# Linear attention on raw rows with a folded output projection, and all spike steps on one engine

### Which function is being tuned?

```
phi(z) = elu(z) + 1
1: q, k, v = split(LN(x) @ Wqkv.T), 16 heads of 8;  q = phi(q); k = phi(k)
   kv = sum_n k v^T per head;  out = (q kv) / (q . sum_n k + 1e-6)
   x += out @ Wproj.T + bproj
2: y = relu(LN(x) @ Wfc.T)^2 @ Wdown.T
   5 spike steps: mem = 0.9 mem + y - (mem > 1); count mem > 1
   x += count / 5
3: q, k rotated; causal softmax attention (one key beyond the diagonal), 2048 x 2048
   x += attn @ v
4: the same as 2, with the same weights
```

### What does the change do?

In the first attention the raw rows are transposed and multiplied, in plain f32, by centred weights for queries and keys only (both by rows); the factor 1/std goes in as the scale of the exponential and the relu. The accumulation sums keys against scaled raw rows (made on GpSimd) in place of values. Then that sum is transposed, multiplied by the value weights, masked to the heads, and multiplied by the output projection into one 128 x 128 matrix. The denominators come from the queries times the broadcast key sums, summed by head; the divided queries are transposed, and one product per tile with the folded matrix gives the stage's output. All spike jobs count all five levels on VectorE, so signs and counts go. The warm-up is 7 matmuls, not 16. The identity and the small weights are loaded from another queue, and the orders of all engines are set anew.

```diff
-WARM_UP = 16
-ON_DVE = [3, 3, 3, 3, 3, 5, 5, 5, 5, 5, 5]
+WARM_UP = 7
+ON_DVE = [5] * 11
 PLAN: "pe"
-turn-0-0 kv-0-0 turn-0-1 kv-0-1 q-0 kv-1-0 kv-1-1 turn-0-2 q-1 acc-0 turn-0-3 kv-2-0 kv-2-1 q-2 kv-3-0 kv-3-1 acc-1
-q-3 acc-2 acc-3 centre-1 ao-0 centre-2 ao-1 at-0 pr-0 at-1 turn-1-0 ao-2 f1-0-0 turn-1-1 f1-0-1 pr-1 f1-0-2 f1-0-3
+turn-0-0 centre-0 turn-0-1 qk-0 turn-0-2 qk-1 qk-2 turn-0-3 qk-3 qk-4 qk-5 acc-0 qk-6 qk-7 acc-1 centre-1 acc-2
+centre-2 acc-3 kxt ksb kvm fold qT-0 pr-0 qT-1 turn-1-0 pr-1 qT-2 f1-0-0 f1-0-1 qT-3 f1-0-2 f1-0-3 turn-1-1 pr-2
...
 PLAN: "dve"
-stats-0-0 stats-0-1 norm-0-0 stats-0-2 lo-0-0 norm-0-1 stats-0-3 lo-0-1 k_phi-0-0 norm-0-2 k_phi-0-1 norm-0-3 lo-0-2
+stats-0-0 stats-0-1 stats-0-2 xa-1 stats-0-3 phi-0 xa-2 phi-1 relus-2 phi-2 phi-3 relus-4 phi-4 phi-5 relus-6 phi-6
+phi-7 w_lo-1 kx kd w_lo-2 z-0 diag rec-0 rec-1 z-2 rec-2 x1-0 rec-3 lo-1-0 qn-3 stats-1-0 sq-0-0 qT-2 x1-1 lo-1-1
...
 PLAN: "pool"
+centre rstd-0-0 rstd-0-1 rstd-0-2 rstd-0-3 rx-0 rx-1 rx-2 rx-3 bias-0 bias-1 z-1 bias-2 qn-0 qn-1 z-3 qn-2 sq-0-1
...
 GpSimd
+                elif step[0] == "rx":
+                    nc.gpsimd.tensor_tensor(
+                        vone[:, TG * g:TG * g + TG, 0:C], xs[:, TG * g:TG * g + TG, :],
+                        rstd[:, 0, TG * g:TG * g + TG].unsqueeze(2).to_broadcast([P, TG, C]),
+                        ALU.mult).then_inc(rx_ready, 1)
 VectorE or GpSimd
+        def weigh_queries(eng, g):
...
+            eng.tensor_tensor(ebuf[:, g % 2, :].rearrange("p (t c) -> p t c", c=C), q_rows(g),
+                              ksum[:].unsqueeze(1).to_broadcast([P, TG, C]), ALU.mult).then_inc(*one(done["z", g]))
+        def divide_queries(eng, g):
...
+            eng.tensor_tensor(
+                rbuf[:, g % 2, :].rearrange("p (t h d) -> p t h d", t=TG, d=HD),
+                q_rows(g).rearrange("p t (h d) -> p t h d", d=HD),
+                rec[:, g % 2, :].rearrange("p (t h) -> p t h", t=TG).unsqueeze(3).to_broadcast([P, TG, HEADS, HD]),
+                ALU.mult).then_inc(*one(done["qn", g]))
 ScalarE ("relus" alike, with ACT.Relu; on VectorE a tensor_scalar)
+                elif step[0] == "exps":
...
+                    for t in range(2):
+                        o = 2 * C * t
+                        last = nc.scalar.activation(ebuf[:, n % 2, o:o + 2 * C], pair_bank(n)[:, o:o + 2 * C], ACT.Exp,
+                                                    scale=rstd[:, 0, 2 * n + t:2 * n + t + 1])
 VectorE
-                        last = nc.vector.tensor_scalar(xn[:, j % 2, t, :], xs[:, k, :], mom[:, n, k, 0:1],
-                                                       rstd[:, n, k:k + 1], ALU.subtract, ALU.mult)
+                elif step[0] == "rec":
...
+                    nc.vector.tensor_reduce(den[:], ebuf[:, g % 2, :].rearrange("p (t h d) -> p (t h) d", t=TG, d=HD), AX_X,
+                                            ALU.add).then_inc(z_ready, 1)
...
+                    nc.vector.reciprocal(rec[:, g % 2, :], den[:]).then_inc(rec_ready, 1)
 TensorE
-                    split_product(O[:], (wh[:, 0:C], wl[:, 0:C]),
-                                  (xh[0][:, g % 2, :], xl[0][:, g % 2, :])).then_inc(q_ready, 1)
...
-                        last = split_product(
-                            bank[:, 2 * C * t:2 * C * t + 2 * C],
-                            (xh[0][:, g % 2, o:o + C], xl[0][:, g % 2, o:o + C]), (wh[:, C:3 * C], wl[:, C:3 * C]))
+                        last = nc.tensor.matmul(bank[:, 2 * C * t:2 * C * t + 2 * C], xa[:, g % 2, o:o + C],
+                                                wa[:, 0:2 * C], start=True, stop=True)
+                    nc.tensor.matmul(O[:, 0:C], ones_f[:], kd[:], start=True, stop=True).then_inc(ksb_ready, 1)
+                    nc.tensor.transpose(H1[:, 0:C], kx[:], id_sb[:]).then_inc(kxt_ready, 1)
+                    nc.tensor.matmul(H0[:, 3 * C:4 * C], wa[:, 2 * C:3 * C], kxt[:], start=True,
+                                     stop=True).then_inc(kvm_ready, 1)
+                    nc.tensor.matmul(H0[:, 0:C], bdT[:], wp[:], start=True, stop=True).then_inc(fold_ready, 1)
-                        last = nc.tensor.matmul((top, bottom)[t // 2][:, o:o + C + HEADS], q_t, bd[:], start=True, stop=True)
-                        last = nc.tensor.matmul(bank[:, C * t:C * t + C], rbuf[:, g % 2, C * t:C * t + C], wp[:],
-                                                start=True, stop=True)
+                        last = nc.tensor.matmul(bank[:, C * t:C * t + C], qphi[:, o:o + C], fold[:], start=True, stop=True)
```

More of the change, by code:

```diff
@@ L126 @@
[L126 to L135, removed]
@@ L161 @@
[L161 to L170, removed]
@@ L171 @@
[L171 to L175, removed]
@@ new lines @@
+row_sum-0 o-0 score_copy-2-0 row_sum-1 qk_lo-1-0 o-1 qk_lo-1-1 stats-2-2 row_sum-2 score_copy-3-0 score_copy-3-1 o-2
+score_copy-4-0 score_copy-4-1 spike-4-0 spike-4-1 row_sum-3 spike-4-2 row_sum-4 spike-4-3 o-3 spike-4-4 xf-4 sin-2
+score_copy-5-0 score_copy-5-1 cos-2 row_sum-5 rot-2-0 rot-2-1 o-4 score_copy-6-0 score_copy-6-1 qk_lo-2-0 qk_lo-2-1
+sq-5-0 o-5 score_copy-7-0 score_copy-7-1 stats-2-3 score_copy-7-2 stats-3-0 row_sum-6 o-6 score_copy-8-0 pt_copy-7-0
+score_copy-8-1 row_sum-7 lo-2-3 score_copy-8-2 o-7 score_copy-9-0 pt_copy-8-0 score_copy-9-1 score_copy-9-2
@@ new lines @@
+pt_copy-8-1 lo-3-1 row_sum-8 pt_copy-8-2 cos-3 sin-3 sq-5-3 rot-3-0 o-8 score_copy-10-0 pt_copy-9-2 score_copy-10-1
+qk_lo-3-0 qk_lo-3-1 score_copy-10-2 row_sum-9 o-9 score_copy-11-0 score_copy-11-1 score_copy-11-2 pt_copy-10-2
+score_copy-11-3 row_sum-10 o-10 score_copy-12-0 score_copy-12-1 score_copy-12-2 score_copy-12-3 pt_copy-11-2
+row_sum-11 pt_copy-12-0 o-11 score_copy-13-0 score_copy-13-1 y-5 score_copy-13-2 score_copy-13-3 pt_copy-12-2
+spike-5-0 pt_copy-12-3 spike-5-1 row_sum-12 stats-3-1 pt_copy-13-0 o-12 lo-3-2 score_copy-14-0 score_copy-14-1 sq-6-2
@@ new lines @@
+score_copy-14-2 row_sum-13 score_copy-14-3 row_sum-14 sq-7-0 o-13 score_copy-15-0 y-6 spike-5-2 stats-3-2 lo-3-3
+spike-5-3 score_copy-15-1 spike-5-4 spike-6-0 spike-6-1 score_copy-15-2 pt_copy-14-2 score_copy-15-3 spike-6-2 xf-5
+spike-6-3 o-14 spike-6-4 stats-3-3 stats-3-4 xf-6 y-7 spike-7-0 spike-7-1 pt_copy-15-3 spike-7-2 spike-7-3 row_sum-15
+spike-7-4 xf-7 spike-8-0 spike-8-1 spike-8-2 o-15 spike-8-3 sq-9-1 spike-8-4 sq-9-3 stats-3-5 xf-8 sq-10-1 spike-9-0
+spike-9-1 spike-9-2 spike-9-3 spike-9-4 xf-9 y-10 spike-10-0 spike-10-1 spike-10-2 spike-10-3 spike-10-4 xf-10
@@ L223, in hybrid_block @@
         mone = sb("mone", TG)
-        xn = sb("xn", 2, TG, C)
         centre = sb("centre", P)
+        xa = sb("xa", 2, W)
+        wa = sb("wa", 3 * C)
+        kx = sb("kx", C)
+        kxt = sb("kxt", C)
         xh = [sb(f"xh{k}", 2, W, dt=F32R) for k in range(2)]
@@ L229, in hybrid_block @@
         rbuf = sb("rbuf", 2, W)
-        qphi = sb("qphi", N_TOK)
-        kphi = sb("kphi", N_TOK)
+        phi = sb("phi", T, 2, C)
         vone = sb("vone", T, C + 1)
-        bd = sb("bd", C + HEADS)
+        bdT = sb("bdT", C)
+        kd = sb("kd", C)
+        ksum = sb("ksum", C)
+        ones_f = sb("ones_f", P)
+        fold = sb("fold", C)
         den = sb("den", TG * HEADS)
-        rec = sb("rec", TG * HEADS)
+        rec = sb("rec", 2, TG * HEADS)
         relu = sb("relu", 2, W)
-        ek, rk = (relu[:, k, :].rearrange("p (r t c) -> p r t c", r=2, t=2) for k in range(2))
         hid = sb("hid", 2, M, W)
@@ L289, in hybrid_block @@
         w_hi, w_lo, consts = sem("w_hi"), sems("w_lo", 3), sem("consts")
+        x0T_ready, qk_ready, rx_ready = sem("x0T_ready"), sem("qk_ready"), sem("rx_ready")
+        kxt_ready, kvm_ready, qnT_ready = sem("kxt_ready"), sem("kvm_ready"), sem("qnT_ready")
+        ones_set, kd_ready, ksb_ready, fold_ready = (sem(n) for n in ("ones_set", "kd_ready", "ksb_ready", "fold_ready"))
+        z_ready = sem("z_ready")
         vnext_zero, vone_set = sem("vnext_zero"), sem("vone_set")
@@ L364, in raw_used, with copy_rows, copy_weights @@
         def raw_used(eng):
-            eng.wait_ge(w_lo[0], 1)
+            eng.wait_ge(centred[0], 1)
             eng.wait_ge(w_lo[2], 1)
+        def copy_rows(eng, copy, g):
+            eng.wait_ge(x0T_ready, g + 1)
+            if g >= 2:
+                eng.wait_ge(qk_ready, 2 * (g - 1))
+            copy(xa[:, g % 2, :], (MB, H1)[g % 2][:]).then_inc(*one(done["xa", g]))
+        def copy_weights(eng, copy, k):
+            eng.wait_ge(centred[0], 1)
+            a, b = ((0, 2 * C), (2 * C, 3 * C))[k]
+            copy(wa[:, a:b], O[:, a:b]).then_inc(*one(done["wa", k]))
@@ new lines, in copy_sums, with copy_sumsT, copy_qT, copy_ksum @@
+        def copy_sums(eng, copy):
+            eng.wait_ge(sum_ready, 1)
+            copy(kx[:], H0[:, 0:C]).then_inc(*one(done["kx",]))
+        def copy_sumsT(eng, copy):
+            eng.wait_ge(kxt_ready, 1)
+            copy(kxt[:], H1[:, 0:C]).then_inc(*one(done["kxt",]))
+        def copy_qT(eng, copy, g):
```

(214 more changed lines are left out.)

232 lines of the change are left out of this document (92 added, 140 removed).

### Where does the old version spend its time?

One profiled execution on the slowest core, in us unless ns is written; L12 is line 12 of the kernel. 1 busy time (PEld: TensorE's weight loads), 2 busy tenths in 40 slices (PEclk: granted clock), 3 DMA queues, 4 the chain that ended last, 5 costly groups with the idle time before them and its releaser, 6 DMA issues.

```text
span 191.4 us, 3938 instructions
## 1 busy us (share of the span) xinstructions
PE 176.8 (92%) x1265; PEld 158.5 (83%) x1268; DVE 148.2 (77%) x465; ACT 115.2 (60%) x270; POOL 48.5 (25%) x74
## 2 busy tenths in 40 slices
PE   7569997999999989889999999999999999999971
PEld 2259986998979968878988999999989989999960
DVE  1888569878578987998997787595959399945984
ACT  2239962757858898767798583175657046755340
POOL 8861000757528040023207000640000200031020
PEclk9979999999999999999999999999999999999997
DMA  5990000000000110300000000000000001100100
GB/s 171 274 298 13 3 2 0 0 3 0 0 3 2 59 53 6 110 0 0 4 2 0 3 0 0 3 0 0 7 0 0 0 3 55 55 3 0 56 28 27
DMA packets 9825, 5.96 MB, mean 31 GB/s; under 512 B 447, under 2 KB 9422, under 8 KB 9806
## 3 DMA queue, kind: packets, MB, share of 16 engines
q1 hardware_dynamic: 9086, 5.25, 9.2%
q10 hardware_dynamic: 720, 0.47, 1.0%
HBM read 4.66 MB, written 1.05 MB: 30 GB/s over the span
## 4 chain that ended last, share of the span: by engine, by line
PE 52%; DVE 9%; issue 4%; ACT 2%; DVEq 0%; ACTq 0%
PE bank_o L1127 15%; PE bank_m L1054 8%; PE bank_p L1115 7%; PE bank_s L922 5%; PE bank_s L924 5%; PE bank_s L923 4%; PE bank_h L922 2%; PE bank_h L924 2%; PE bank_h L923 2%; DVE rot L825 1%; PE bank_m L954 1%; PE bank_p L1090 1%; DVE stat L695 1%; PE bank_h L1035 1%; DVE ql L848 1%
## 5 line engine op out<-in xcount | busy, mean ns | idle before, releaser
L1127 PE MATMUL bank_o<-vone,pt 128*128 128x128 f32 x272 | 34.9, 274 | 0.0
L1127 PEld LDWEIGHTS bank_o<-vone,pt 128*128 128x128 f32 x272 | 33.4, 191 | 0.9
L1054 PE MATMUL bank_m<-wd,hid 128*128 128x128 f32 x256 | 32.3, 276 | 1.0 <-DVE hid L841 0.9
L1054 PEld LDWEIGHTS bank_m<-wd,hid 128*128 128x128 f32 x256 | 30.6, 192 | 2.0 <-DVE hid L841 1.3
L616 ACT ACTIVATE relu<-bank_h 128x512 f32<-128x512 f32 (+2 forms) x44 | 20.7, 484 | 10.4 <-PE bank_h L924 6.8
L684 ACT COPY pt<-bank_p 128x512 f32<-128x512 f32 (+3 forms) x29 | 15.0, 521 | 13.5 <-PE bank_p L1115 12.3
L476 POOL TENSOR_SCALAR veps<-mom 128x4 f32<-128x4 f32 (+2 forms) x19 | 5.2, 275 | 64.0 <-DVE mom L699 63.8
L804 DVE SCALAR_TENSOR_TENSOR spiked<-y,spiked 128x512 bf16<-128x512 f32 (+2 forms) x34 | 18.0, 529 | 0.6
L516 POOL TENSOR_TENSOR hid<-relu 128x512 f32<-128x512 f32 (+2 forms) x11 | 9.1, 843 | 36.3 <-ACT relu L616 36.3
L922 PE MATMUL bank_s<-kh,qh 128*128 128x512 f32 (+3 forms) x43 | 17.6, 410 | 0.3 <-DVE kl L848 0.2
L695 DVE BATCH_NORM_STATS2 stat<-xs 128x6 f32<-128x128 f32 x64 | 14.1, 280 | 3.5 <-DMA xs<-in_x 3.3
(11 more groups left out here) (146 smaller groups left out, 423.6 us busy)
## 6 DMA issues: line engine op xcount, KB each, us to landing
xs<-in_x SPq DMA_DIRECT2D x4, 256.0 KB, 5.2
cos_sb<-in_cos SPq DMA_DIRECT2D x4, 256.0 KB, 4.7
sin_sb<-in_sin SPq DMA_DIRECT2D x4, 256.0 KB, 5.4
out_x<-xs SPq DMA_DIRECT2D x3, 256.0 KB, 2.3
mask_sb<-in_mask SPq DMA_DIRECT2D x1, 320.0 KB, 8.0
w_fc_sb<-in_w_fc SPq DMA_DIRECT2D x1, 256.0 KB, 7.7
wd<-in_w_down SPq DMA_DIRECT2D x1, 256.0 KB, 7.8
hid<-in_w_qkv ACTq DMA_DIRECT2D x1, 192.0 KB, 3.6
```

The source lines that it names most:

```text
L1054: last = nc.tensor.matmul(MB[:, C * t:C * t + C], hid[:, j % 2, m, P * t:P * t + P], wd[:, m, :], start=(m == 0), stop=(m == M - 1))
L1127: last = nc.tensor.matmul(O[:, C * (i % TG):C * (i % TG) + C], pt[:, n % 3, P * b:P * b + P], v[:, k, :], start=(k == 0), stop=(k == i))
```

### How fast was the old version?

| what | before |
|---|---|
| time, median of 3 | 193.72 us |
| the profiled execution's span | 191.4 us |
| TensorE busy | 176.8 us (92%) |
| TensorE weight load busy (overlaps) | 158.5 us (83%) |
| VectorE busy | 148.2 us (77%) |
| ScalarE busy | 115.2 us (60%) |
| GpSimd busy | 48.5 us (25%) |

### What happened to the run time?

Change in run time: +3.2%.

The changed kernel takes 200.26 us (198.79 to 201.5) against 193.70 us of the kernel before, measured beside it: a ratio of 1.0323 with a 95% interval of 1.0255 to 1.0391. It is slower. The profiled execution's span is 198.3 us, against 191.4.

What follows compares the result with a forecast made beforehand. The prediction took the time to be TensorE's work after its late start. From 193.7 us it took 6 for matmuls, added 1.5 for VectorE waits and took 1 for the start: 188.2, given as 188.0, range 184.0 to 192.0.

Steps and rivals of the forecast that it cites:

- first step: Whole kernel: time is TensorE's work after its late start; removed matmul time and an earlier first spike stage count.
- The spike term: Spike jobs: counts off TensorE save about 2.9 us; ten added VectorE steps, 5.3 us, return perhaps 1.5 us as waits.
- its price for the steps: VectorE, spike jobs: ten added spike steps of 0.53 us each, 5.3 us.
- The front: First attention: starts two to three microseconds sooner, but a new serial chain follows the accumulation; 1 us net gain.
- The chain: After the accumulation: key sums, fold, weighing, reciprocal, GpSimd division and transposes, set against the sooner start; 1 us net gain.
- The matmul sum: TensorE: query-key matmuls (4.1 us) and counts (2.9) go, centring and small matmuls add 1.3; net about 6 us less.
- The way to slower that was named: Chain and extra VectorE and GpSimd steps leave TensorE waiting: 196 us; slower by over 1% given 0.10.
- the prediction's terms for the first attention: First attention: 3.1 us of the 6 us of matmuls removed, and 1 us for the start.

### Why was the prediction wrong?

The prediction was 188.0 us, from 193.7 less 6 us of matmuls, plus 1.5 for VectorE, less 1 for an earlier start (188.2, rounded). Measured were 200.3. Its first step was that the time is TensorE's work after a late start, so that matmuls removed come off the time. They did not: TensorE's busy time is 176.7 us against 176.8, and its idle time in the profiled span grew from 14.6 to 21.6 us, by as much as the span (191.4 to 198.3).

**The main cause of the slower time** is that the change took work from TensorE and gave work to VectorE and GpSimd in two stretches where TensorE then waited for them: the front (the first attention up to the first up-projection) and 40 to 110 us. The spike steps are the larger part: in the kernel before, moving them alone cost 3.5 us (197.49 against 193.96; 2.0%, interval 1.4 to 2.6%), and behind the changed first attention 4.2 us (3.4% above before, against 1.4%). The changed first attention costs the other part: with the old spike split and the old later orders behind it the kernel took 197.18 us, 1.4% more than before (0.5 to 2.3%).

**The spike term was mis-sized.** The prediction took 2.9 us off for the counts and gave 1.5 back for ten VectorE steps: a net gain of 1.4 us. Measured alone, the move is a net loss of 3.5. The prediction knew that VectorE was loaded, and its price for the steps (ten of 0.53 us, a mean over three widths) was near: at the lengths before, the added steps come to 5.8 us. But it priced their share on the path by guess. From 65 to 90 us VectorE was busy 22.9 of 25 us. With this move alone TensorE's idle time between 40 and 110 us rose from 2.5 to 7.7 us, so most of the steps' time came through, and its waits for VectorE there rose from 0.8 to 4.4 us. ScalarE, which had made the signs, had more room (busy 19.9 of the 25 us).

**The front came out with the wrong sign.** The prediction gave it 1 us of gain: a start two to three microseconds sooner, less a new chain behind the key sum. The first half was right: the first transposes need no statistics and ran at 4.75 us instead of 8.18, and the last key products ended 3.0 us earlier (23.42 against 26.43). The chain was mis-sized: from there to the first up-projection of the spike stage it took 14.0 us instead of 8.3 (12.2 with GpSimd's scaled rows and bias cut to one column per tile), so the up-projection started at 37.42 us instead of 34.76. Part of that is order: the second projection now stands ahead of the up-projection. Two things were missed.

- The chain (transposes, small products, weighing, sum by head, reciprocal, division) leaves TensorE idle: busy 5.15 of 10 us between 20 and 30. To the first projection the way is 7.4 us instead of 4.9. Then TensorE's granted clock was 0.53 of full in the next ten, and its own links of the chain took nearly twice as long (2.07 and 1.91 us for a projection of four tiles, 1.16 and 1.05 in the kernel before). How much of that an execution meets varies: the changed kernel's four took 198.79 us at a mean granted clock of 0.977, 200.12 and 200.4 at 0.969, and 201.5 at 0.961.
- GpSimd's steps lengthen VectorE's. Beside the scaled rows (four in 4.95 us) and the bias (two in 3.39 us) three phi steps took 1.29, 1.55 and 1.75 us instead of 0.69. With these GpSimd steps cut to one column per tile, the phi steps took 0.69 in the mean, the up-projection started at 34.19 us, and the kernel took 196.78 us, 3.5 less. The Trainium skill (SBUF — State Buffer, "Who interferes with whom") says that a VectorE instruction with two SBUF inputs contends with a GpSimd instruction that reads SBUF, and one with at most one SBUF input, outside its 2-port modes, does not. The trace agrees on both: phi, with two SBUF inputs, stretched; two relus from PSUM took 0.86 us beside full GpSimd steps and 0.88 beside thinned ones. One phi step beside the scaled rows kept its 0.69 us; there the GpSimd step was the longer one, 1.50 us instead of 1.04. The prediction priced each engine alone.

The thinned kernel also relieves GpSimd's own queue and happened to meet the full clock earlier, so not all of the 3.5 us is shown to be VectorE's lengthening. What the rows show of it is 1.4 us at the copy of the key sum (22.03 against 23.46 us); in three other profiled executions with full GpSimd steps the copy came later still, at 24.10 to 24.52 us.

**The matmul sum was near where it can be checked, but worth nothing.** The 32 query-key records were busy 8.4 us, against the 8 assumed; the new centring and the four small products about 2.5, against 1.3. But TensorE's busy time did not fall, with 72 records fewer. One reason is the lower clock, which busy time counts as work: between 30 and 40 us 41 records took 8.56 us, where 69 took 8.85 before. It is not the only one: the spike move alone took 12 records away, at the mean clock of the kernel before, and left 176.7 us as well. What holds the rest was not tested.

**The way to slower that was named** (removed matmuls turn into idle time and the spike steps come on top, 196 us) was in the main the mechanism measured; it got a chance of 0.10 and missed the lengthened phi steps and the lower clock.

**Not seen to matter:** the new later orders (with the old ones and all spike steps on VectorE the kernel took 201.36 us, no better than the changed kernel) and the 19 squares on GpSimd as against ScalarE (on ScalarE the kernel took 201.87 us, though VectorE's steps became shorter). With GpSimd's steps cut to one column and the old spike split and orders together the kernel took 195.17 us, still 0.5% above before (0.05 to 0.94%), where the prediction's terms for the first attention (3.1 us of its 6 for matmuls, 1 for the start) would put it 4 us below. What took those 4 us stays open; the longer chain, which no run took out, is the likely place.

### What carries over to other kernels?

Before work moves off a busy TensorE, read the receiving engine's busy time in the stretch where it will run, not over the span. Here VectorE was busy 23 of 25 us for part of the way, and ten more steps came back as 5 us of TensorE idle time, more than the 2.9 us that the removed matmuls were priced at. Tensor steps given to GpSimd are not free for VectorE: time a step with two SBUF inputs beside such work before it is priced. And price a serial chain of small steps by its links, with TensorE idle between them; here the links behind it ran at the lower clock as well.

### What was not expected of the hardware?

A VectorE step of 512 columns from two SBUF tiles went from 0.69 us to as much as 1.75 beside GpSimd products: 1.06 us more, about as long as the shorter GpSimd steps (1.04). In one case it was the GpSimd step that became longer and VectorE's that did not. And shortening VectorE's busy time by 4.2 us (the squares back on ScalarE) did not make the kernel faster, though VectorE was its fullest engine after TensorE; that ScalarE's place in the chain from relu to square then ends last is a guess that no run here tests.
